# Row sums of the probabilities in 32-column products, three TensorE passes per pair of key tiles instead of four

**Profile.** One profiled execution on the slowest core, in us unless ns is written; L12 is line 12 of the kernel. 1 busy time (PEld: TensorE's weight loads), 2 busy tenths in 40 slices (PEclk: granted clock), 3 DMA queues, 4 the chain that ended last, 5 costly groups with the idle time before them and its releaser, 6 DMA issues.

```text
span 1321.7 us, 19484 instructions; the slowest of 8 cores (1292.6 to 1321.7 us)
## 1 busy us (share of the span) xinstructions
PE 1156.3 (87%) x6406; PEld 491.0 (37%) x6524; DVE 519.0 (39%) x856; ACT 596.2 (45%) x826; POOL 400.2 (30%) x471
## 2 busy tenths in 40 slices
PE   3677987889788889898888879799999999999998
PEld 2343332233233333333333324344444444444443
DVE  6672466544543444444443339600420131032013
ACT  3544776677665556656565547543013103201300
POOL 4283334200356545454446520240210010011000
PEclk9897998999999999999999989989999999999999
DMA  9984999920335655344527698998440141033022
GB/s 230 191 140 58 104 114 115 110 37 1 108 79 156 168 139 123 117 148 124 137 73 125 143 175 258 236 172 164 146 148 1 41 151 64 0 128 127 1 64 96
DMA packets 91894, 155.74 MB, mean 118 GB/s; under 512 B 25587, under 2 KB 54315, under 8 KB 91798
## 3 DMA queue, kind: packets, MB, share of 16 engines
q0 software_dynamic: 69488, 85.81, 38.0%
q1 hardware_dynamic: 21746, 68.31, 15.2%
q10 hardware_dynamic: 564, 0.37, 0.1%
HBM read 219.92 MB, written 58.21 MB: 210 GB/s over the span
## 4 chain that ended last, share of the span: by engine, by line
PE 70%; DMA 9%; DVE 7%; issue 7%; ACT 5%; POOL 1%; DVEq 0%; another core or an unknown queue 0%; SPq 0%; ACTq 0%; POOLq 0%
PE ps L1113 17%; PE ps L1129 17%; PE ps L945 8%; PE ps L889 6%; PE ps L1014 4%; PE ps L1040 4%; DMA we<-ewb_scr,widx 4%; PE ps L880 3%; PE ps L1044 3%; ACT p L1240 3%; PE ps L1090 3%; DMA wqk<-Wq 2%; DMA xy_scr<-xo 2%; DVE qraw L1358 2%; PE psh L936 1%
## 5 line engine op out<-in xcount | busy, mean ns | idle before, releaser
L1240 ACT ACTIVATE p<-ps,negc 128x1024 bf16<-128x1024 f32 (+1 forms) x320 | 300.0, 980 | 204.0 <-PE ps L1014 193.4
L1129 PE MATMUL ps<-w2r,h 128*128 128x512 bf16 x1003 | 223.2, 379 | 1.2 <-issue 0.2
L1113 PE MATMUL ps<-yn,w 128*128 128x512 bf16 x1003 | 223.0, 382 | 1.1
L1309 ACT ACTIVATE h<-ps 128x512 bf16<-128x512 f32 x128 | 76.4, 597 | 319.5 <-PE ps L1113 319.5
L778 POOL DMA_INDIRECT we<-ewb_scr,widx x156 | 160.2, 1027 | 187.6 <-PE ps L945 153.7
L945 PE MATMUL ps<-we,xT 128*128 128x512 bf16 x605 | 154.8, 382 | 41.9 <-DMA we<-ewb_scr,widx 18.6
L889 PE MATMUL ps<-xn,wqk 128*128 128x512 bf16 x482 | 126.9, 386 | 23.4 <-DVE qraw L1358 7.9
L1113 PEld LDWEIGHTS ps<-yn,w 128*128 128x128 bf16 x1024 | 100.8, 98 | 122.4 <-issue 3.3
L1129 PEld LDWEIGHTS ps<-w2r,h 128*128 128x128 bf16 x1024 | 98.8, 98 | 123.9 <-issue 6.8
L856 POOL DMA_INDIRECT g<-yx_scr,posu x16 | 23.6, 1476 | 366.4 <-DVE ob L1774 354.2
L1040 PE MATMUL ps<-p,v 128*64 128x512 bf16 (+3 forms) x640 | 116.7, 366 | 13.9 <-DVE p L1650 13.7
(11 more groups left out here) (221 smaller groups left out, 1142.8 us busy)
## 6 DMA issues: line engine op xcount, KB each, us to landing
yx_scr<-orow SPq DMA_DIRECT2D x39, 512.0 KB
ewb_scr<-ew POOLq DMA_DIRECT2D x64, 256.0 KB, 13.8
xt<-x SPq DMA_DIRECT2D x16, 512.0 KB, 12.4
w<-W POOLq DMA_DIRECT2D x32, 256.0 KB, 15.2
xr<-x SPq DMA_DIRECT2D x16, 512.0 KB, 8.9
xy_scr<-xo SPq DMA_DIRECT2D x16, 512.0 KB, 10.2
w2r<-W POOLq DMA_DIRECT2D x32, 256.0 KB, 22.8
ob<-xy_scr SPq DMA_DIRECT2D x16, 512.0 KB, 4.5
```

What stands on the lines that cost most here:

```text
L1113: i = e.matmul(pb[j % 4], W1R[j // 8][:, o:o + 128], YN[b][:, k * 512:(k + 1) * 512], start=k == 0, stop=k == 7)
L1129: i = e.matmul(pb[4 + u % 2 * 2 + hf], H16[hk][:, o * 128:(o + 1) * 128], W2R[:, hk * D + hf * 512:hk * D + (hf + 1) * 512], start=q == 0, ...
L1240: e.activation(A(P[i % NPB], q0, [[1024, 128], [512, 2], [1, w]]), A(ps, i % 2 * 1024 + q0, [[4096, 128], [512, 2], [1, w]]), AF.Exp, bias ...
L1309: e.activation(H16[j][:, :], pb[j % 4], AF.Relu).then_inc(S["act_h"], 1)
```

**Old kernel.**

- times of three executions, us: 1335.39 (median), 1331.49, 1364.01
- the profiled execution: its own time, us: 1323.23
- its span on the slowest core (core 6), us: 1321.7
- spans of the eight cores, us: 1292.6 to 1321.7
- mean granted clock of the cores: 0.966 to 0.978
- busy, us: PE / DVE / ACT / POOL: 1156.3 / 519.0 / 596.2 / 400.2
- `values` runs from / to, us: 130.5 / 782.1

**Computes.**

```python
xn = layernorm(x)                        # x: 8 x 2048 x 1024
# attention block
h = rms_norm(xn, ln1_w)
q, k, v = h @ Wq, h @ Wk, h @ Wv         # 16 heads of 64
q, k = q / |q|, k / |k|
attn = softmax(mask((q @ k.T + rel_bias[bucket]) * scale))   # causal, 2048 x 2048 per head
y = (attn @ v) @ Wo + xn
z = relu(rms_norm(y, ln2_w) @ W1) @ W2 + y
# expert block: softmax gate over 10 (2 of them null), top 2, 8 experts of 1024 x 1024
out = x + z + sum_e combine_w[:, e] * (xn @ expert_w[e] + expert_b[e])
```

**Modification.**

- `values` takes two steps at once. The two sum products have 32 columns each, and go to different rows of bank 5 for the even and the odd key tile; the matmuls are ordered so that three groups each fill 128 output columns: (V head 0, both sums of the even tile), (V head 0 of the odd tile, V head 1 of the even tile), (both sums of the odd tile, V head 1 of it).
- At the end of a block VectorE copies bank 5 to bf16 (`sumh`), forms a second bf16 part (`sums`) and copies bank 4 to `yraw`. A new short fill unit D multiplies `sums` by a constant 128x128 matrix `comb` into a fill bank, which joins the two halves and spreads them over 64 rows; ScalarE takes Ln and Exp of that bank, and VectorE multiplies `yraw` by it.
- Units V8 to V11 are emptied by VectorE instead of ScalarE. Routing on VectorE is handed out in smaller portions, with one large comparison cut in two. The split of the expert bias moves from before the last steps to step NM-14, in portions.
- Some loads move: one x load waits for a weight load, four of the `Wo` loads come earlier. The transposes before W1 use a ring of four half banks instead of two.

```diff
-PARTS = {"P": 4, "V": 4, "Z": 1, "X": 2, "E": 4, "C": 1, "R": 2, "M": 8, "J": 1, "B": 1, "I": 8}
+PARTS = {"P": 4, "V": 4, "Z": 1, "X": 2, "E": 4, "C": 1, "R": 2, "M": 8, "D": 1, "J": 1, "B": 1, "I": 8}
...
-        den = bool(DENAT[m])
-        if den:
-            a0 = max(a0, t0 + 1.5 if m < NM else t) + 1.4
-            events.append((a0 + 0.1, "y", DENAT[m][0]))
+        for n in DENAT[m]:
+            events.append((t + 0.1, "dn", n))
+            shorts.insert(0, (("D", n), t + 1.6))
...
-    onesP = tab("onesP", (128, 64), BF16)
+    onesP = tab("onesP", (128, 32), BF16)
+    comb = tab("comb", (128, 128), BF16)
...
+            if tt == 4:
+                e.wait_ge(ld_qk[0], 256)
             if tt + 8 < NTT:
...
+            elif kind == "D":
+                on.wait_ge(S["dve_dt"], n + 1)
+                i = e.matmul(bank, comb[:, :], sums[n >= 12][:, :], start=True, stop=True)
...
         def values(s):
+            def v(d, hd, q0, **kw):
+                o = (kt + d) * 512 + (2 * c + hd) % 8 * 64
+                return e.matmul(pb[4][64 * hd:64 * hd + 64, q0:512], Vt[c // 4][:, o:o + 64],
+                                P[(s + d) % NPB][:, hd * 512 + q0:hd * 512 + 512], **kw)
+
+            def total(d, hd, q0):
+                r = 64 - 64 * d + 32 * hd
+                return e.matmul(pb[5][r:r + 32, q0:512], onesP[:, :],
+                                P[(s + d) % NPB][:, hd * 512 + q0:hd * 512 + 512],
+                                start=kt == 0, stop=final)
...
             if kt == 0 and n >= 1:
-                on.wait_ge(S["dve_y"], n)
-                on.wait_ge(S["act_dl"], n)
...
+                on.wait_ge(S["dve_yr"], n)
+                on.wait_ge(S["dve_dt"], n)
+            v(0, 0, qa, start=kt == 0, stop=False)
+            total(0, 0, qa)
+            total(0, 1, qa)
+            on.wait_ge(S["act_exp"], s + 2)
+            on.wait_ge(S["dve_near"], NEARS[s + 2])
+            v(1, 0, qb, start=False, stop=final)
+            v(0, 1, qa, start=kt == 0, stop=False).then_inc(S["pe_pv"], 1)
+            if b == 0 and kt == 0:
+                e.matmul(pb[5][0:64, 0:qb], blk1[0:64, 64:128], blk1[0:64, 0:qb],
+                         start=True, stop=True)
+            total(1, 0, qb)
+            total(1, 1, qb)
+            v(1, 1, qb, start=False, stop=final).then_inc(S["pe_pv"], 1)
...
-            if t >= 2:
-                on.wait_ge(S["act_ev"], t - 1)
+            if t >= 4:
+                on.wait_ge(S["act_ev"], t - 3)
...
+        def sums_out(u):
+            n = u[1]
+            on.wait_ge(S["pe_f"], USE[u] + 1)
+            on.wait_ge(S["dve_y"], n)
+            e.activation(lnU[:, :], pb[fill_psum(u)], AF.Ln, bias=epsc[:, 3:4]
+                         ).then_inc(S["f_act"], 1)
+            on.wait_ge(S["f_act"], FREE[u])
+            e.activation(lnU[:, :], lnU[:, :], AF.Exp, scale=-1.0).then_inc(S["act_den"], 1)
...
+        def sums_in(n):
+            k = n >= 12
+            assert not k or rt[0] == RT_END
+            on.wait_ge(S["pe_pv"], LASTS[n] + 1)
+            if n >= 1:
+                on.wait_ge(S["pe_f"], USE[("D", n - 1)] + 1)
+                on.wait_ge(S["dve_y"], n)
+            C(sumh[k][:, :], pb[5]).then_inc(S["dve_dh"], 1)
+            on.wait_ge(S["dve_dh"], n + 1)
+            STT(sums[k][:, :], sumh[k][:, :], negm[:, 0:1], pb[5], ALU.mult, ALU.add
+                ).then_inc(S["dve_dt"], 1)
+            C(yraw[k][:, :], pb[4]).then_inc(S["dve_yr"], 1)
...
-            TT_(Y[b][:, c * 512:(c + 1) * 512], pb[4], lnU[:, :], ALU.mult
+            TT_(Y[b][:, c * 512:(c + 1) * 512], yraw[n >= 12][:, :], lnU[:, :], ALU.mult
```

More of the change, by code:

```diff
@@ L97 @@
 PART_US = {"P": 2 * MM, "V": 2 * MM, "E": 2 * MM, "Z": 0.25, "X": 0.37, "C": 0.5, "R": 1.0,
-           "M": 0.65, "J": 0.25, "B": 0.4, "I": 0.4}
-PARTS = {"P": 4, "V": 4, "Z": 1, "X": 2, "E": 4, "C": 1, "R": 2, "M": 8, "J": 1, "B": 1, "I": 8}
-SHORT = ("Z", "X", "C")
+           "M": 0.65, "D": 0.25, "J": 0.25, "B": 0.4, "I": 0.4}
+PARTS = {"P": 4, "V": 4, "Z": 1, "X": 2, "E": 4, "C": 1, "R": 2, "M": 8, "D": 1, "J": 1, "B": 1, "I": 8}
 def _cost(u):
@@ L186, in _base_us @@
     if m:
-        t += 0.1 + 2 * MM * (_cols(2 * m - 2)[1] + _cols(2 * m - 1)[1]) / 512
+        t += 0.1 + MM * (2 * _cols(2 * m - 2)[1] + _cols(2 * m - 1)[1]) / 512
     return t
@@ L196, in _spans @@
         nx = GROUPS[c - E_FROM] if c >= E_FROM else 4 if c == 2 else 0
-        total = sum(map(_cost, _longs(c))) + nz * _cost(("Z", 0)) + nx * _cost(("X", 0))
+        total = (sum(map(_cost, _longs(c))) + nz * _cost(("Z", 0)) + nx * _cost(("X", 0))
+                 + 4 * _cost(("D", 0)))
         lo, hi = 0.0, 50.0
@@ L255, in emit, with emit_short @@
                 events.append((t + 0.1, "out", u))
+        def emit_short(k, b):
+            nonlocal t, act_at
+            u, ready = shorts.pop(k)
+            t = max(t, ready)
+            for part in range(PARTS[u[0]]):
+                emit(u, part, b)
+            if u[0] in ("Z", "D"):
+                zact[m].append(u)
+                act_at = max(act_at, t + 0.1) + 1.4
+                bank_at[b] = act_at - 0.6
+                events.append((act_at + 0.1, "ring" if u[0] == "Z" else "y", u[1]))
+            if u[0] == "X":
+                x_at[u[1]] = t + 1.2
+        for k, (u, ready) in enumerate(shorts):
+            if u[0] == "D" and u[1] not in DENAT[m]:
+                emit_short(k, 1 - side)
+                if open_ is None:
+                    side = 1 - side
+                break
         while filled < target - 0.25:
@@ L269, in _schedule @@
                 if pick is not None:
-                    u, ready = shorts.pop(pick)
-                    for part in range(PARTS[u[0]]):
-                        emit(u, part, other)
+                    emit_short(pick, other)
                     hosted = True
[L274 to L280, removed]
                     continue
@@ L292, in _schedule @@
                                   if u[0] == "Z" and t - r > 4.0), None)
+                force = next((k for k, (u, r) in enumerate(shorts)
+                              if u[0] == "D" and t >= r - 0.3), force)
                 if nxt is not None and nxt[0] == "P" and nxt[1] >= NQ:
@@ L297, in _schedule @@
                 if force is not None:
[L298 to L301, removed]
+                    emit_short(force, other)
                     side = other
[L303 to L309, removed]
                     continue
@@ L362, in _on_act @@
 def _on_act(u):
-    return u[0] in ("Z", "J") or (u[0] == "V" and u[1] < 12)
+    return u[0] in ("Z", "D", "J") or (u[0] == "V" and u[1] < 8)
+_ys = [v for v in DVE_ORDER if v[0] in ("dn", "y")]
+assert _ys == [(k, n) for n in range(len(LASTS)) for k in ("dn", "y")]
 FREED, _na, _nd = [], 0, 0
@@ L378 @@
 RT_B = 34
-RT_END = 75
+RT_END = 77
 class Waits:
@@ L441, in build_nc @@
     blk1 = tab("blk1", (128, 128), BF16)
-    onesP = tab("onesP", (128, 64), BF16)
+    onesP = tab("onesP", (128, 32), BF16)
+    comb = tab("comb", (128, 128), BF16)
+    negm = tab("negm", (128, 1), F32)
     epsc = tab("epsc", (128, 8), F32)
@@ L483, in build_nc @@
     lnU = at("lnU", (128, 512), F32, 166 * KB)
+    sumh = [at("sumh0", (128, 512), BF16, 78 * KB), at("sumh1", (128, 512), BF16, 184 * KB)]
+    sums = [at("sums0", (128, 512), BF16, 79 * KB), at("sums1", (128, 512), BF16, 185 * KB)]
+    yraw = [at("yraw0", (128, 512), F32, 86 * KB), at("yraw1", (128, 512), F32, 186 * KB)]
     We = [at(f"we{i}", (128, 4096), BF16, (168 + 8 * i) * KB) for i in range(2)]
@@ L586, in build_nc @@
         pool_set dve_xo dve_rp pool_xb act_xb dve_nm dve_ix
-        dve_set dve_bn dve_xn dve_xf dve_gt dve_sq dve_ring dve_near dve_y dve_rt dve_hs
+        dve_set dve_bn dve_xn dve_xf dve_gt dve_sq dve_ring dve_near dve_y dve_dh dve_dt dve_yr dve_cm dve_rt dve_hs
         dve_vm dve_c dve_yt dve_y16 dve_bi dve_o dve_eb dve_w dve_nb dve_sb dve_z
-        act_set act_rs act_l act_l2 act_cv act_lg act_lnz act_rz act_exp act_dl act_den act_gx
+        act_set act_rs act_l act_l2 act_cv act_lg act_lnz act_rz act_exp act_den act_gx
         act_xn act_sq act_ev act_r2 act_h act_rat
@@ L828, in pool_prog @@
                     w1_load(0, g - 9)
+                if g == 20 and hf == 0:
+                    e.wait_ge(S["pe_f"], USE[("P", 47)] + 1)
+                if 20 <= g < 24 and hf == 0:
+                    wo_load(g - 20)
                 if g == 32 and hf == 0:
                     e.wait_ge(S["pe_f"], USE[("P", 63)] + 1)
-                if 32 <= g < 36:
-                    wo_load(2 * (g - 32) + hf)
+                if 32 <= g < 36 and hf == 1:
+                    wo_load(g - 28)
                 if g >= 36:
@@ L1021, in values @@
             c, b, kt = STEP[s]
-            q0, w = _cols(s)
             n = 4 * c + b
+            qa, qb = _cols(s)[0], _cols(s + 1)[0]
+            final = kt + 1 == 4 * b + 3
+            def v(d, hd, q0, **kw):
```

(96 more changed lines are left out.)

**Forecast.** TensorE was taken to bound attention; passes saved 21 and 7 us, joins gave back 7, waits about cancelled: 1335 - 21 = 1314, plus 1 for opening matmuls and moved loads, 1315 us, range 1299 to 1332.

**Outcome.** The edit cost 8.1% of the run time.

The changed kernel takes 1440.93 us (median of 10 executions, 1427.19 to 1556.17). The ratio to the kernel before, measured in the same rounds, is 1.081, 95% interval 1.074 to 1.087. All ratios here leave out executions in which the chip slowed the cores of one die; without them the medians are 1328 us before and 1435 us after, 107 us more. The granted clock is as before (0.969 to 0.976 over the cores), so the time is not lost to the clock.

The account below looks back on a forecast made before the run.

Parts of the forecast that it names:

- The bound: Attention stretches: TensorE sets the pace, busy 86 us of 100, so a pass taken out should shorten the stage.
- The step that failed: Products of `values`: two of 32 and one of 64 columns run side by side, so a pair of steps takes three passes.
- 28 us were to be saved: Passes of `values`: 21 us saved over 96 pairs off the diagonal, 7 us over the diagonal pairs of 32 blocks.
- The stated way to the other side: Products of `values`: 32-column ones don't run three at a time, four passes or more, about 1350 us; slower by over 2%: 0.07.
- The three VectorE operations added per block: VectorE at about 0.7 us each per block: 68 us in all over 650 us, some ten points more load.
- some 10 us of new waits: PE's waits for transposed rows and the joining unit grow by some 10 us, about cancelled by shorter waits elsewhere.
- the finer routing portions: Routing on VectorE: takes away about half of the 13.7 us that values waited for biased probabilities.
- The ring of four half banks before W1: Transposes before W1: the ring takes away about 5 of the 7.5 us of waiting.
- the gain that was meant: Attention: three passes per pair of steps, less 7 us for 32 joining products, save net 21 us.

**Why the prediction was wrong.**

**The bound was read rightly.** The prediction had TensorE set the pace in attention. PE was busy about 86 us of 100 there before and after, and what was added to its products arrived in the time: 103 us for the products of `values` and 7 for the joins, against 109 us more on core 4.

**The step that failed: that a 64-column product and two 32-column products run side by side because two of 64 do.** They don't. In the changed kernel they come as five groups, 0.32 to 0.34 us apart, in place of the four at 0.22 of before; a pair of full key tiles takes 1.66 us against 0.99. Summed over all pairs that is 103 us of TensorE time where 28 us were to be saved. With the sum products alone put back to 64 columns, and the join, the VectorE work, the schedule and the loads kept, the ratio to the kernel before fell from 1.081 to 1.019. With the 32-column sums kept and only the order changed, so that like stands beside like (both V pairs, then all four sums), it fell to 1.021. The mixed shapes are the main cause: about 82 of the 107 us.

**It is the mixture of shapes, not the banks, the number or the width.** In the kernel before, with V of one head beside the sum of the other, 64 columns each and in two banks, the time stayed (0.998). Four 32-column sums ran in a single pass (0.33 us with the change of shape). With only one sum of the kernel before split in two halves of 32 columns, same data and same bank, it took 1.054 times as long. The Trainium skill, TensorEngine Tiling (Array Packing), section Key Properties, says that changing the tiling mode drains TensorE. The traces agree in that every change costs 0.11 us: with all sums of the kernel before given as groups of four 32-column products, no pass was added, yet every group took 0.33 us instead of 0.22 and the kernel 1.027 times as long. At each change the load of the next weights, about 0.10 us, starts only with its product, where behind the same shape it starts some 0.21 us ahead.

**The cost of a change of shape was in the rows of before, and was not read.** In the kernel before, the four score products (two side by side, so two passes, 0.43 us) began at 501.63, and V only at 502.16, 0.53 us later. The last sum pair began at 502.83 and the next 128-column product at 503.15: 0.32 us, not 0.22. Both edges are changes of shape. The prediction priced every pass at 0.22 us and gave the new order, which has four such edges inside a pair, none.

**The stated way to the other side was the right one, and its price and chance were too low.** It had 32-column products not running three at a time, 1350 us, at 7% for slower by over 2%. That counted four passes at 0.22 us. The measured 0.67 us more per pair are one pass (0.22) and four changes of shape (0.11 each); over all pairs they cost 103 us and not 0. An assumption on which the whole gain hangs, and which no row shows, deserved far more than 7%.

**The waits were mis-sized too.** The three VectorE operations added per block took 22.1 + 23.9 + 21.9 = 68 us, as forecast. The estimate that some 10 us of new waits are cancelled by shorter ones was too kind: with the sums back in 64 columns and the rest of the change kept, 1.9 points, some 25 us, are left. On core 4 of that kernel PE's waits for VectorE, added up, were 124 us against 77 before, while those for DMA and ScalarE fell from 54 to 29: 22 us more together, and the 32 joins themselves are 7. Letting the join go without waiting for its sums gained nothing (1.020), so that wait is not the price. Whether it is the join's turn in the two fill banks, VectorE's fuller queue or the new portions of routing was not separated and stays open.

**The small gains.** The wait of `values` for biased probabilities fell from 13.7 to 3.7 us. Not all of that is the finer routing portions, for which half was forecast: on core 4 the wait was 9.8 us before, 5.5 with the sums back in 64 columns, and 2.6 in the changed kernel, where the slower products give VectorE more time. The ring of four half banks before W1, forecast to save 5 us, saved nothing: a 7.5 us wait for ScalarE became one of 8.5 us for VectorE's `y`.

**Even the gain that was meant might not have shown.** With the 32-column sums grouped as four, three passes per pair do happen: 0.88 us per full pair against 0.99 with four pairs of 64 columns. The 10 us of TensorE time so saved can't be seen in the result (1.021 against 1.019, each known to about one point).

**What to carry to other kernels.**

Products that are to share a pass of TensorE should have the same tile shape, as 64-column and 32-column ones never shared one here: put like beside like, and count a change between shapes (rows or columns of the stationary tile) as measured here, 0.11 us, half a pass of 512 queries. When a saving rests on an overlap, look in the trace for exactly that pair of shapes; if it isn't there, the saving is a guess, and its chance should say so. Compare the spacing of starts across groups, not only within them: it shows both the overlap and the price of the edges.

**What the runs showed of the hardware that was not expected.**

- A 64-column and a 32-column product don't run side by side, in any of the places seen: the three sums of a step took 0.63 us, against 0.22 for a pair of 64 columns and 0.33, edge included, for four of 32.
- Two 64-column products that write different PSUM banks start 0.01 us apart and cost nothing more.
- A change of tile shape takes 0.11 us at full clock. Some 480 changes more (three per pair of key tiles) lengthened the kernel by 35 us, two thirds of the 53 us that they add up to; with one sum split, about 72 of 108 us arrived.
- Between groups of one shape the weights are loaded about 0.21 us ahead of their products (502.19 for 502.40), while the group before runs; where the shape changes the load, 0.10 us, starts only with its product (573.43 for 573.44).
